# Eight-core transformer layer: another order of loads, casts and copies, and the causal mask added on PE in place of a product on POOL

**Trace summary.** How to read it: one execution, slowest core, us unless ns; L and a number is a source line. 1 busy time by engine, 2 the same in 40 slices (tenths; PEclk the granted TensorE clock), 3 DMA queues, 4 the chain that set the end, 5 groups by cost and what they waited for, 6 DMA issues and landing times.

```text
span 3436.8 us, 44276 instructions; the slowest of 8 cores (3418.0 to 3436.8 us)
## 1 busy us (share of the span) xinstructions
PE 3247.8 (95%) x15874; PEld 1499.3 (44%) x15874; DVE 1072.8 (31%) x1515; ACT 1075.9 (31%) x1072; POOL 461.3 (13%) x635
## 2 busy tenths in 40 slices
PE   4999779899997888999999999999999999999999
PEld 2554334444443433444444444444444444444444
DVE  4653546566665667221110000111110000100111
ACT  3543658688887889100000000000000000000000
POOL 0001423323222213211100000000000000000000
PEclk9999889999999999999999999999999999999999
DMA  7571764434433223865544445558344444453563
GB/s 198 174 195 28 103 134 125 134 90 135 136 90 104 73 89 76 180 155 74 80 37 40 40 39 108 87 89 107 68 37 40 41 37 37 38 49 33 91 109 63
DMA packets 102114, 306.06 MB, mean 89 GB/s; under 512 B 11152, under 2 KB 11280, under 8 KB 90640
## 3 DMA queue, kind: packets, MB, share of 16 engines
q0 software_dynamic: 39920, 121.75, 33.1%
q1 hardware_dynamic: 61984, 181.48, 15.4%
HBM read 527.68 MB, written 56.62 MB: 170 GB/s over the span
## 4 chain that ended last, share of the span: by engine, by line
PE 82%; DMA 6%; ACT 4%; issue 3%; DVE 2%; POOL 2%; SPq 0%; ACTq 0%; DVEq 0%; POOLq 0%
PE pair L836 19%; PE pair L793 19%; PE pair L807 19%; PE pair L653 5%; PE pair L699 4%; PE pair L720 4%; ACT pbuf L1199 3%; PE pair L613 3%; PE pair L665 3%; PE pair L603 3%; DMA xp<-xr 2%; DMA xrow<-xr 1%; DMA wo_sb<-wob 1%; POOL pbuf L550 1%; PE pair L818 1%
## 5 line engine op out<-in xcount | busy, mean ns | idle before, releaser
L1199 ACT ACTIVATE pbuf<-pair,bias,rall 128x1024 bf16<-128x1024 f32 (+3 forms) x640 | 676.3, 1075 | 201.4 <-PE pair L699 177.0
L793 PE MATMUL pair<-xn,gbuf 128*128 128x512 bf16 x3072 | 680.4, 380 | 0.1
L807 PE MATMUL pair<-xn,ubuf 128*128 128x512 bf16 x3072 | 678.7, 379 | 0.0
L836 PE MATMUL pair<-dbuf,fuse 128*128 128x512 fp8e4 x3072 | 663.4, 379 | 0.0
L1223 ACT ACTIVATE gact<-pair,gus_sb 128x1024 bf16<-128x1024 f32 x96 | 107.0, 1114 | 1570.3 <-PE pair L793 1570.3
L1097 DVE SCALAR_TENSOR_TENSOR fuse<-pair,gus_sb,gact 128x1024 bf16<-128x1024 f32 x96 | 123.3, 1284 | 1181.3 <-PE pair L807 1181.3
L836 PEld LDWEIGHTS pair<-dbuf,fuse 128*128 128x128 bf16 x3072 | 300.6, 98 | 362.5
L807 PEld LDWEIGHTS pair<-xn,ubuf 128*128 128x128 fp8e4 x3072 | 300.5, 98 | 362.5
L793 PEld LDWEIGHTS pair<-xn,gbuf 128*128 128x128 fp8e4 x3072 | 300.3, 98 | 359.9 <-issue 2.5
L720 PE MATMUL pair<-pbuf,vtok 128*128 128x512 bf16 (+3 forms) x1280 | 345.5, 352 | 21.8 <-ACT avc L1181 16.9
L699 PE MATMUL pair<-qhat,khat 128*128 128x512 bf16 (+3 forms) x1280 | 344.9, 351 | 15.8 <-ACT pbuf L1199 11.0
(11 more groups left out here) (104 smaller groups left out, 1874.6 us busy)
## 6 DMA issues: line engine op xcount, KB each, us to landing
xrow<-xr SPq DMA_DIRECT2D x32, 1024.0 KB, 6.7
wq_sb<-wq POOLq DMA_DIRECT2D x32, 1024.0 KB, 10.7
wo_sb<-wob SPq DMA_DIRECT2D x16, 2048.0 KB, 9.5
gbuf<-gw POOLq DMA_DIRECT2D x96, 256.0 KB, 5.3
ubuf<-uw POOLq DMA_DIRECT2D x96, 256.0 KB, 7.3
dbuf<-dw POOLq DMA_DIRECT2D x48, 512.0 KB, 9.8
xp<-xr SPq DMA_DIRECT2D x64, 256.0 KB, 7.1
x1d<-x1p SPq DMA_DIRECT2D x64, 256.0 KB, 5.9
```

Source lines behind the costliest of these rows:

```text
L793: last = eng.matmul(bank(b0 + th), gbuf[m % 4].bitcast(FP8)[:, dc * 128:(dc + 1) * 128], xn2[:, 4 * th:4 * th + 4, dc, :], start=dc == 0, ...
L807: last = eng.matmul(bank(b0 + 2 + th), ubuf[m % 4].bitcast(FP8)[:, dc * 128:(dc + 1) * 128], xn2[:, 4 * th:4 * th + 4, dc, :], start=dc == ...
L836: last = eng.matmul(bank(tt), fuse[:, 8 * icb + j, tt * 128:(tt + 1) * 128], dbuf[q % 4].bitcast(FP8)[:, j * 512:(j + 1) * 512], start=icb ...
L1199: eng.activation(out=pbuf[:, r % NP, :, off:512], in_=pair[sg % 2][:, :, off:512], func=AF.Exp, bias=bias[:, kvh:kvh + 1], scale=rall[:, k ...
```

**Old kernel.**

| what | value |
|---|---|
| time, median of 3 runs | 3438.85 us (3437.26 to 3442.24) |
| the profiled execution's own time | 3438.33 us |
| its span (slowest core) | 3436.8 us; cores 3418.0 to 3436.8 |
| TensorE (PE) busy | 3247.8 us, 95% |
| VectorE (DVE) busy | 1072.8 us, 31% |
| ScalarE (ACT) busy | 1075.9 us, 31% |
| GpSimd (POOL) busy | 461.3 us, 13% |
| chain that ended last | PE 82%, DMA 6%, ACT 4%, issue 3%, DVE 2%, POOL 2% |
| POOL's mask product (L550) | 256 times, 859 ns each |

**Computes.**

```python
x = x + attn(layernorm(x))        # x: (4, 4096, 2048) f32
x = x + ffn(layernorm(x))

def attn(x):                       # 16 query heads, 4 key/value heads, 128 wide
    q, k, v = x @ Wq, x @ Wk, x @ Wv
    q, k = rmsnorm(q) * q_gamma, rmsnorm(k) * k_gamma
    scores = where(causal, q @ k.T / sqrt(128), lowest)
    return softmax(scores) @ v @ Wo + x     # + x: the normalised x

def ffn(x):                        # inner size 6144, weights rounded to fp8
    gate = silu((x @ gate_w) * gate_scale)
    return ((gate * (x @ up_w) * up_scale) @ down_w) * down_scale
```

**Change tried.**

- Start: POOL loads the identity first, wv and wk in four quarters each with a semaphore for each quarter, wk only when x tile 2 has landed; SyncE holds x tiles 1, 2 and 6 back until quarters of wv or wk are there. The small constants are loaded after x tile 3, and VectorE computes from them after tile 2.
- The casts of the four Wo blocks are issued in the projection stage, interleaved with the first wq loads, in place of from the attention slots 2, 5 and 8 (the first: after tile 24).
- In attention, the loads of residual pieces (xp), the stores of the sums (x1), the loads back (x1l) and the stores of the turned halves (tst) come in another order, the loads ahead by two pieces or one half; the second of a slot's two "affine" operations is at step 3.
- The mask: after the score matmul of a diagonal step, a second matmul accumulates identity x mask tile (0 or -1e30, 128 columns) into the same PSUM area. POOL's product and its semaphore are gone.
- The last value product of a slot is issued ahead of the filler of that step, in place of behind it.

```diff
@@ -373,9 +375,17 @@
                     eng.dma_start(out=wo_sb[:, :, :], in_=wob[fch]).then_inc(d_wo, 16)
 
                 load_x(0)
-                eng.dma_start(out=gk_sb[:, :], in_=gk).then_inc(d_cst, 16)
-                eng.dma_start(out=gus_sb[:, :], in_=gus).then_inc(d_cst, 16)
                 for i in range(1, 32):
+
+                    if i == 1:
+                        eng.wait_ge(d_wv[1], 16)
+                    elif i == 2:
+                        eng.wait_ge(d_wv[3], 16)
+                    elif i == 4:
+                        eng.dma_start(out=gk_sb[:, :], in_=gk).then_inc(d_cst, 16)
+                        eng.dma_start(out=gus_sb[:, :], in_=gus).then_inc(d_cst, 16)
+                    elif i == 6:
+                        eng.wait_ge(d_wk[1], 16)
                     load_x(i)
                     if i % 8 == 5 and i > 8:
 
@@ -385,9 +395,12 @@
                         eng.dma_start(out=xnq[GSEQ[gp] // 2], in_=xq[:, :, :, :]).then_inc(d_xs[GSEQ[gp] // 2], 16)
                 for n in range(NSLOT):
                     qc, hp = divmod(n, 8)
+                    if n == 6:
+
+                        eng.wait_ge(s_st, 8)
+                        load_xp(0)
+                        load_xp(1)
                     halves = [g[1] for g in FILL[n] if g[0] == "l"]
-                    if len(halves) > 1:
-                        load_x1l(halves[0])
                     if hp == 6 and qc < 3:
                         eng.wait_ge(s_f, FIDX["q", 8 * qc + 7, 1] + 1)
                         eng.wait_ge(d_xs[qc + 1], 16)
@@ -395,21 +408,20 @@
                             eng.dma_start(out=xq[:, t, :, :], in_=xnq[qc + 1, :, t * D:(t + 1) * D]).then_inc(d_xq[t], 16)
                     if qc and hp in (0, 2, 4):
                         load_wo(qc - 1, hp // 2)
-                    if n > 0:
-                        for w in [g[1] for g in FILL[n - 1] if g[0] == "w"]:
-                            store_x1(w)
-                        for lc in [g[1] for g in FILL[n - 1] if g[0] == "l"][-1:]:
-                            store_ts(lc)
-                    now = [g[1] for g in FILL[n] if g[0] == "w"]
-                    for w in now:
-                        load_xp(w)
-                    if len(halves) == 1:
-                        load_x1l(halves[0])
+                    if n in (16, 24):
+                        load_x1l(halves[0] if halves else 8)
+                    if len(halves) > 1:
+                        load_x1l(halves[0] + 1)
+                        store_ts(halves[0])
+                    if halves and halves[-1] < 15 and halves[-1] != 7:
+                        load_x1l(halves[-1] + 1)
+                    for w in [g[1] for g in FILL[n] if g[0] == "w"]:
+                        store_x1(w)
+                        load_xp(w + 2)
                     if qc and hp == 5:
                         load_wo(qc - 1, 3)
-                    if len(halves) > 1:
-                        load_x1l(halves[1])
-                        store_ts(halves[0])
+                    if halves:
+                        store_ts(halves[-1])
                     if n == 30:
                         eng.wait_ge(s_f, FIDX["q", 31, 1] + 1)
                         eng.wait_ge(d_ts, 16 * 16)
@@ -417,12 +429,8 @@
                             eng.dma_start(out=xn2[:, j, :, :], in_=xn2d[j]).then_inc(d_xn2, 16)
 
                 load_wo(3, 0)
-                for w in (46, 47):
-                    store_x1(w)
                 eng.wait_ge(s_av, NREAL)
                 eng.dma_start(out=dsB[:, :], in_=dsr).then_inc(d_ds, 16)
-                load_xp(48)
-                load_xp(49)
                 load_x1l(16)
                 for kind, hf, icg in UNITS[:NU0]:
                     if kind == "w":
@@ -468,9 +476,13 @@
 
             @blk.gpsimd
             def _(eng):
-                eng.dma_start(out=wv_sb[:, :, :], in_=wv).then_inc(d_wv, 16)
                 eng.dma_start(out=ident[:, :, :], in_=cm).then_inc(d_cm, 16)
-                eng.dma_start(out=wk_sb[:, :, :], in_=wk).then_inc(d_wk, 16)
+                for t in range(4):
+                    eng.dma_start(out=wv_sb[:, 4 * t:4 * t + 4, :], in_=wv[:, 2048 * t:2048 * (t + 1)]).then_inc(d_wv[t], 16)
+
+                eng.wait_ge(d_xr[2], 16)
+                for t in range(4):
+                    eng.dma_start(out=wk_sb[:, 4 * t:4 * t + 4, :], in_=wk[:, 2048 * t:2048 * (t + 1)]).then_inc(d_wk[t], 16)
 
                 def load_wq(n):
                     if n >= 2:
@@ -480,12 +492,12 @@
                 def cast_wo(j):
                     eng.dma_start(out=wob[j], in_=wo[j]).then_inc(d_wob[j], 16)
 
-                eng.wait_ge(s_nrm, 16)
-                load_wq(0)
-                eng.wait_ge(s_nrm, 20)
-                load_wq(1)
-                eng.wait_ge(s_nrm, 24)
-                cast_wo(0)
+                for j in range(6):
+                    eng.wait_ge(s_nrm, 10 + 3 * j + j // 3)
+                    if j in (2, 4):
+                        load_wq(j // 2 - 1)
+                    else:
+                        cast_wo((0, 1, 0, 2, 0, 3)[j])
                 load_wq(2)
 
                 def affine(w):
@@ -527,28 +539,18 @@
                     ls = [g[1] for g in FILL[n] if g[0] == "l"]
                     if n + 3 < NSLOT:
                         load_wq(n + 3)
-                    if n in (2, 5, 8):
-                        cast_wo(1 + (n - 2) // 3)
                     if n == 31:
                         eng.wait_ge(s_qh, 32)
                         load_gu(0, 0)
                         load_gu(0, 1)
                     last = len(STREAM[n]) - 1
                     for idx, (kind, k) in enumerate(STREAM[n]):
-                        if ws and idx == 1:
-                            affine(ws[0])
-                        if ws and idx == last // 4:
-                            affine(ws[1])
+                        if ws and idx in (1, 3):
+                            affine(ws[idx // 2])
                         if len(ls) > 1 and idx == 2:
                             norm2(ls[0])
                         if ls and idx == last // 2 + 1:
                             norm2(ls[-1])
-                        if kind == "s" and k >= 8 * qc:
-                            kt, off, mk = _key(qc, k)
-                            r = REAL[n, k]
-                            eng.wait_ge(s_e, SIG[n, kind, k] + 1)
-                            eng.tensor_tensor(pbuf[:, r % NP, :, off:off + 128], pbuf[:, r % NP, :, off:off + 128],
-                                              ident[:, mk:mk + 1, :].broadcast_to([128, 2, 128]), ALU.mult).then_inc(s_m, 1)
                 eng.wait_ge(s_av, NREAL)
                 load_gu(0, 2)
                 load_gu(0, 3)
@@ -600,6 +602,8 @@
                         eng.wait_ge(s_ve, vuse - 1)
                     xb = xnT[GSEQ[i // 4] % 2]
                     for dc in range(DC):
+                        if i == 0 and dc % 4 == 0:
+                            eng.wait_ge(d_wv[dc // 4], 16)
                         last = eng.matmul(bank(4 + vuse % 2), xb[:, i % 4, dc, :], wv_sb[:, dc, :], start=dc == 0, stop=dc == DC - 1)
                     last.then_inc(s_v, 1)
                     vuse += 1
@@ -610,6 +614,8 @@
                         if 4 * gp + kvh >= 2:
                             eng.wait_ge(s_kh, 4 * gp + kvh - 1)
                         for dc in range(DC):
+                            if gp == 0 and kvh == 0 and dc % 4 == 0:
+                                eng.wait_ge(d_wk[dc // 4], 16)
                             last = eng.matmul(bank(6 + kvh % 2), wk_sb[:, dc, kvh * 128:(kvh + 1) * 128], xb[:, :, dc, :],
                                               start=dc == 0, stop=dc == DC - 1)
                         last.then_inc(s_k, 1)
@@ -618,6 +624,7 @@
                     nonlocal vuse
                     eng.wait_ge(s_ve, vuse - 1)
                     eng.wait_ge(s_sq, 4 * gp + 4)
+                    eng.wait_ge(s_pre, 9)
                     for kvh in range(4):
                         for ts in range(4):
                             c = 2 * (4 * kvh + ts)
@@ -627,18 +634,13 @@
                     vuse += 1
 
                 eng.wait_ge(d_cm, 16)
-                eng.wait_ge(s_pre, 9)
                 for i in range(-2, 32):
                     if i + 2 < 32:
                         turn(i + 2)
                     if i < 0:
                         continue
-                    if i == 0:
-                        eng.wait_ge(d_wv, 16)
                     values(i)
                     if i % 4 == 3:
-                        if i == 3:
-                            eng.wait_ge(d_wk, 16)
                         keys(i // 4)
                     if i % 4 == 0 and i > 0:
                         kstats(i // 4 - 1)
@@ -697,7 +699,10 @@
                     eng.wait_ge(s_e, sg - 1) if sg >= 2 else None
                     for h in range(2):
```

(41 more changed lines are left out.)

**Effect.** The kernel now needs 0.7% less time.

The kernel became faster by 0.7%: the ratio to the kernel before is 0.993, with a 95% interval of 0.9911 to 0.9949. The changed kernel took 3417.12 and 3412.95 us, some 24 us less; its profiled execution took 3417.12 us, with a span of 3415.5 us. Two further executions, with one die or both at a lower clock, are left out; the median of all four, 3460.93 us, contains them.

The account below looks back on a forecast made before the run. In the first 1,500 us TensorE was taken to set the pace but to wait, mostly for late data. Savings of 100 us and costs of 34 us gave 3439 - 100 + 34 = 3373 us, range 3328 to 3408.

Parts of the forecast that it names:

- The casts: Wo weight casts moved from attention into the projection stage, DMA share 0.53: 28 of the 30.5 us wait for xq saved.
- a part of 6 us: Allowance of 6 us for waits that reappear elsewhere: x tiles slowed by the casts, and ScalarE.
- The start: Before the first keys: x tile 0 and wv first, wk held back; work begins some 20 us earlier, 17 us counted.
- The mask: Attention's diagonal steps: 512 matmuls of 128 columns at 56 ns each, all on the path, cost 28 us.
- The prefetch: Loads behind the waits for xnp (23.6 us) and x1p (22.4 us), issued only after other stores: 36 of 46 us saved.
- The earlier value product: Attention: last value product issued ahead of the filler takes perhaps 9 of the 16.9 us of waits for avc.
- The clock: Where TensorE idles its granted clock is 0.88; without the idle time 10 us come back.

**Why the prediction was wrong.**

The forecast was 3373 us, 66 us less than before; measured were 24 us less. The direction was right and the time lay above the range. The step that failed is the one on the weight casts: moved into the projection stage they were to save 28 us, and they cost 30. Beside it the start gave 2 us in place of 17, the loads ahead of need, the earlier value product and the clock gave less than was counted, and the mask, counted as a cost of 28 us, gained 27.

- **The casts** were forecast to fit into the projection stage, whose DMA share was 0.53, to take 28 us off the wait for xq, and to cost no more than a part of 6 us. The projection stage behind the first keys grew from 223.9 to 271.3 us. This is the main cause of the small gain: with the four casts in their old place and all else changed the kernel took 3385.45 us (one execution; 3384.5 and 3390.21 us with one hold of the start removed besides), 30 us less than the changed kernel, and that stage 225 us; with the casts alone moved early the kernel before became 15 us slower (ratio 1.0044). In attention they gave 14 us in the changed kernel, where the wait for xq, the normalised x for the query projection, went from 26.3 to 14.9 us. Moved alone they took 26 of the 30.5 us of that wait away, as forecast, and one core's attention stage became 41 us shorter; its projection stage became 39 us longer. The share of 0.53 was an average over a stage whose x tiles (128 rows of the input each) land in 7.5 us (median) and at most 21.4. With the early casts the median was 8.9 us, but the longest took 51.0 us, and VectorE, where the projection of each tile begins, waited 48.0 us for x tiles in place of 3.9. In a stretch with two casts the x tiles took 42.7 us (median), where a cast's packet held an engine for 3.8 us and an x tile's for 0.49 us. The Trainium skill, DMA: Bandwidth & Descriptors, section Queues, rings and completion order, says that a DMA engine alternates between the queues at the granularity of packets; the trace agrees, since with the casts in quarters, in packets of 0.48 us, the x tiles of the same stretch landed in 19.3 us. That kernel was no faster beyond its interval (ratio 0.9927, 0.9891 to 0.9962): its DMA engines were 94% busy from 90 to 275 us, and the median x tile of the stage took 18.1 us in place of 8.9. So the bytes of the casts were a load there in small packets too; how the loss divides between the length of the packets and the bytes stays open.
- **The start** was forecast to give 17 us, from a stream of work that begins 20 us earlier. The prediction took the transfer of 38.09 us for that of x tile 0. It was a later tile's: VectorE began on the first two tiles at 23.1 and 28.2 us, the first of them behind a wait for the small constants (gus), and stood waiting for the third until 41.7 us. In the kernel before (start, us, what, and in brackets the idle time before it), VectorE and then TensorE:

```profile
41.67 2.47 DVE L906 BATCH_NORM_STATS2 bnst<-xrow 128x6 f32<-128x512 f32 x4 [9.73 <-DMA xrow<-xr]
```

```profile
33.80 1.87 PE L589 MATMUL pair<-ident,xnb 128*128 128x128 bf16 x16 [33.80 <-ACT xnb L1143]
53.57 5.17 PE L603 MATMUL pair<-wv_sb,xnT 128*128 128x512 bf16 x16
```

  In the changed kernel the first transpose comes at 30.7 in place of 33.8 us and the first values at 43.3 in place of 53.6 us, 10 us earlier and not 20; the first keys ended at 83.9 in place of 85.6 us. The first keys need x tiles 0 to 3, wv and the beginning of wk, and the pipeline of statistics runs some tiles ahead. The changed kernel's chain in this stretch (start, us, what) goes through wv, an x tile, wk and another x tile:

```profile
3.77 19.92 DMA wv_sb<-wv
...
23.76 7.56 DMA xrow<-xr
...
32.37 15.92 DMA wk_sb<-wk
...
48.43 9.28 DMA xrow<-xr
...
70.13 13.81 PE pair L619 x64
```

  The DMA share of the first 60 us is 0.93. With one hold removed, that on x tile 6, the keys came 3 us earlier and the time was the same. So the transfers of x, wv and wk fill this stretch, and the new order moved the first values but hardly the keys; other orders weren't tried.
- **The mask** was forecast to cost 28 us, 512 matmuls of 56 ns on the path, against no gain in the sum for the product it replaces. Moved alone, it made the kernel 27 us faster (ratio 0.9922, 0.9901 to 0.9944). With no mask at all the kernel was 45 us faster, so the product on POOL had cost 45 us and the matmuls cost 20 (known to about 10). TensorE's recorded wait for the product, 4.8 us, hides this cost. It stood in other rows: with the mask alone moved, TensorE's waits for POOL's later work, for VectorE's sums and for transfers fell by some 40 us, and VectorE's additions of 128x768 took 558 ns in place of 720.
- **The prefetch** was forecast to take 36 of 46 us of waits for x1p (the sums with the residual) and xnp (the second layernorm's output). All 46 went, but 22 of them went with the mask alone. What the start, the new order of loads and the earlier value product bring together, with the clock, is the step from 3411 us (mask alone) to 3385 us (all but the early casts), 26 us, where the forecast had 17 + 36 + 9 + 10 = 72, less 6; the parts weren't tried apart.
- **The earlier value product** was forecast to take 9 of the 16.9 us of waits for avc, ScalarE's copy of a slot's value product. They are 16.6 us. In the kernel before, the copies had waited only 2.4 us in all for TensorE, so their input wasn't what made them late; that they came late for their place behind other work on ScalarE is likely, but wasn't tested.
- **The clock** was forecast to give 10 us back. The granted clock of the attention stage went from 0.95 to 0.99, and that of the projection stage fell from 1.00 to 0.92, where TensorE now idled for 44 us in place of 3; the same matmuls were busy there for 6.8 us more. What the higher clock gave in attention wasn't priced apart.

The attention stage as a whole gained 65 us where the sum of its terms gives 28 + 36 + 9 + 10 - 28 = 55 us. That these are close is luck: the mask gained 27 us where it was to cost 28, 55 us better, and the other terms gave 38 us where 83 were counted. With that cancelled, what is left of the error lies ahead of attention: 47 us lost in place of at most 6 behind the first keys, 2 gained in place of 17 before them.

**What to carry to other kernels.**

Before a bulk cast is moved into a stage with spare DMA share, work out the time of one packet of each queue (window x 16 x share / packets): a queue of long packets beside one of short packets can multiply the landing time of the transfers that meet it, and a stage that lives on a stream of tiles pays for the longest landing, which neither the average share nor the median shows. Price an operation on a helper engine by all engines that wait for it and by how much their own instructions stretch beside it, not by the wait of the busiest engine alone; a run without the operation tells its price. An earlier first matmul is worth little where all the bytes up to a later point are needed and the DMA engines are busy for the whole of that time.

**What the runs showed of the hardware.**

- A cast of a 2048 KB weight block in rows of 8192 elements ran in packets of 3.8 us; the same block in quarters of 2048 elements a row in packets of 0.48 us, with 2592 packets in place of 608 for the same 10.49 MB of the four casts and two wq loads. Beside the first an x tile of 1024 KB took up to 51.0 us, beside the second up to 34.0, and without an early cast up to 20.1.
- 128-column accumulating matmuls behind each score matmul cost 39 ns each in the time of the kernel, less than the 56 ns at which such matmuls follow one another; that part of them fell where TensorE would have waited is likely, but wasn't measured apart.
- VectorE's additions of two SBUF tiles were 29% and 55% longer (720 against 558 ns, 450 against 290 ns) with POOL's product in the kernel. Those 1024 wide, most of which have no product beside them, took 723 and 700 ns.
